# Summing the squares with one whole-array product a round, and holding one GpSimd piece until the last feed-forward split

## The edit

The sum of squares of a round is now one product: a 128 by 128 stationary of ones in float32r times two columns, one for the gate and up weights, one for the down weights of the round before, where before there was one product of a 128 by 1 stationary for each of the two. A product of plain float32 shows as two instructions in the trace. The two sums land in two columns of the PSUM bank, the comparison writes two bfloat16 flags, and these are read together as one 32-bit integer. Since the operands have to be float32r, ScalarE copies each sum of squares to a second tensor once it is written, and the product waits for that copy. On GpSimd the third of the three low pieces of the next key and query weights, and all after it, waits for the low part of the hidden values of the last round.

```diff
 
 
         (xt_hi, xt_lo, acc, xn, scaled, raw, rope_sb, mask_sb, identity, small_sb, ds_sb, stats, moments,
-         var_eps, power, rstd, peaks, ones, flags, zeros, table_set) = tensors(
+         var_eps, power, rstd, peaks, rounded, ones, flags, zeros, table_set) = tensors(
             ctx, xt_hi=([P, KB, SEQ], F32R), xt_lo=([P, KB, SEQ], F32R), acc=([P, TILES, HID], F32),
             xn=([P, TILES, HID], F32), scaled=([P, TILES, HID], F32),
             raw=([P, RAW_SLOTS, SLOT_TILES, HID], F32), rope_sb=([P, 2, SEQ], F32),
             mask_sb=([P, 4 * P], F32), identity=([P, P], F32), small_sb=([P, 4 * PAIRS], F32), ds_sb=([P, HID], F32), stats=([P, TILES, 6], F32),
             moments=([P, TILES, 2], F32), var_eps=([P, TILES], F32), power=([P, TILES], F32),
-            rstd=([P, TILES], F32), peaks=([P, 2 * PAIRS], F32), ones=([P, 1], F32),
-            flags=([1, PAIRS + 1], F32), zeros=([P, HID], BF16), table_set=([P, 1], F32))
+            rstd=([P, TILES], F32), peaks=([P, 2 * PAIRS + 2], F32), rounded=([P, 2 * PAIRS + 2], F32R), ones=([P, P], F32R),
+            flags=([1, 2 * PAIRS + 2], BF16), zeros=([P, HID], BF16), table_set=([P, 1], F32))
 
         with ExitStack() as ff:
             gu_hi, gu_lo, d_hi, d_lo, gated, h32, h_hi, h_lo = tensors(
...
         xt_ready, xt_hi_done, xt_lo_done = sem("xt_ready"), sem("xt_hi_done"), sem("xt_lo_done")
         gu_hi_done, d_hi_done, ff_lo_done = sem("gu_hi_done"), sem("d_hi_done"), sem("ff_lo_done")
 
+        peak_summed = [sem(f"{part}_peak_summed") for part in ("gu", "d")]
         peak_done = [sem(f"{part}_peak_done") for part in ("gu", "d")]
         ones_set, squares_summed, flag_done = sem("ones_set"), sem("squares_summed"), sem("flag_done")
         gate_ready, up_ready, silu_done, h32_done = sem("gate_ready"), sem("up_ready"), sem("silu_done"), sem("h32_done")
...
                 engine.wait_ge(proj_ready, UNITS * KV_HEADS)
             else:
                 engine.wait_ge(wo_ready, TILES * (n - 1))
+
+        def peak_at(r, which):
+
+            return 2 * r + 3 * which
+
+        def flag_of(r):
+
+            return flags[0:1, 2 * r:2 * r + 2].bitcast(I32)
 
         def unit_bank(u):
             heads = 1 if u == KEYS else 2
...
             def sum_squares(r):
 
 
+
                 parts = [(0, r)] * (r < PAIRS) + [(1, r - 1)] * (r > 0)
                 for which, of in parts:
                     pe.wait_ge(peak_done[which], of + 1)
                 if r > 0:
 
                     pe.wait_ge(flag_done, r)
-                for n, (which, of) in enumerate(parts):
-                    mm = nc.tensor.matmul(bank[FLAG_BANK][0:1, r:r + 1], ones[:], peaks[:, 2 * of + which:2 * of + which + 1],
-                                          start=n == 0, stop=n == len(parts) - 1)
-                mm.then_inc(squares_summed, 1)
+                nc.tensor.matmul(bank[FLAG_BANK][:, 2 * r:2 * r + 2], ones[:], rounded[:, 2 * r:2 * r + 2],
+                                 start=True, stop=True).then_inc(squares_summed, 1)
 
             def by_flag(r, work):
 
                 pe.wait_ge(flag_done, r + 1)
-                large_ones = pe.value_load(flags[0:1, r:r + 1].bitcast(I32))
+                large_ones = pe.value_load(flag_of(r))
                 with pe.If_ne(pe.to_reg(large_ones), 0):
                     work(r, True)
                 with pe.Else():
...
                 if r > 0:
 
                     act.wait_ge(peak_done[which], r)
+                else:
+                    act.wait_ge(ones_set, 1)
                 first, last = (0, GU_TILES) if which == 0 else (GU_TILES, SLOT_TILES)
                 src = integers(r, first, last)
                 nc.scalar.activation(squares[which][:, 0:(last - first) * HID], src.rearrange("p t c -> p (t c)"),
-                                     ACT.Square, accum_out=peaks[:, 2 * r + which:2 * r + which + 1]
-                                     ).then_inc(peak_done[which], 1)
+                                     ACT.Square, accum_out=peaks[:, peak_at(r, which):peak_at(r, which) + 1]
+                                     ).then_inc(peak_summed[which], 1)
+
+                act.wait_ge(peak_summed[which], r + 1)
+                nc.scalar.activation(rounded[:, peak_at(r, which):peak_at(r, which) + 1],
+                                     peaks[:, peak_at(r, which):peak_at(r, which) + 1], ACT.Copy).then_inc(peak_done[which], 1)
 
             def silu(r):
                 act.wait_ge(small_loaded, 16)
...
 
             def compare(r):
                 dve.wait_ge(squares_summed, r + 1)
-                nc.vector.tensor_scalar(flags[:, r:r + 1], bank[FLAG_BANK][0:1, r:r + 1], EXACT_SQUARES, None,
+                nc.vector.tensor_scalar(flags[:, 2 * r:2 * r + 2], bank[FLAG_BANK][0:1, 2 * r:2 * r + 2], EXACT_SQUARES, None,
                                         ALU.is_ge).then_inc(flag_done, 1)
 
             def low_if_large(r):
 
                 dve.wait_ge(flag_done, r + 1)
-                large_ones = dve.value_load(flags[0:1, r:r + 1].bitcast(I32))
+                large_ones = dve.value_load(flag_of(r))
                 with dve.If_ne(dve.to_reg(large_ones), 0):
 
                     if r >= 2:
...
             pool.wait_ge(identity_cleared, 1)
             nc.gpsimd.affine_select(identity[:], identity[:], [[-1, P]], ALU.not_equal, 1.0, base=0,
                                     channel_multiplier=1).then_inc(identity_set, 1)
-            nc.gpsimd.memset(ones[:], 1.0).then_inc(ones_set, 1)
+            nc.gpsimd.memset(f32(ones[:]), 1.0)
+            nc.gpsimd.memset(f32(rounded[:]), 0.0).then_inc(ones_set, 1)
             pool.wait_ge(power_set, 1)
             for t in range(TILES):
                 pool.wait_ge(eps_added, t + 1)
...
 
             for u in range(UNITS):
                 times_sin(u)
-            for u in range(UNITS):
-                piece_low("qk", 1, u)
+            piece_low("qk", 1, KEYS)
+            piece_low("qk", 1, QUERIES_A)
+
+            pool.wait_ge(h_lo_done, PAIRS)
+            piece_low("qk", 1, QUERIES_B)
             for piece in range(2):
                 piece_low("v", 1, piece)
             pool.wait_ge(tables_loaded, 32)
```

## What the kernel has to compute

```python
xn = _layernorm(x, axis=-1)
x = x + attention(xn, wq, wk, wv, wo) + feed_forward(xn, gate_t, up_t, down_t, gate_s, up_s, down_s)

# attention: 32 query heads, 8 key/value heads of 128, rotary positions,
# a sliding window of 128 over 256 tokens, softmax, product with wo
# feed_forward, with integer weights drawn from -1, 0, 1 and 1792 hidden units:
gate_out = x_flat @ (gate_t.astype(float32) * gate_s[:, None]).T
up_out = x_flat @ (up_t.astype(float32) * up_s[:, None]).T
hidden = silu(gate_out) * up_out
out_flat = hidden @ (down_t.astype(float32) * down_s[:, None]).T
```

## Where the time went without the edit

| | before |
|---|---|
| median of 3 runs | 216.09 us (215.85 to 216.37) |
| the profiled execution, its own time | 215.96 us |
| its span, slowest core (core 1) | 214.1 us, granted clock 0.984 |
| span of the other cores 0, 2, 3, 4, 5, 6, 7 | 212.8, 212.8, 211.4, 211.1, 210.6, 213.1, 212.3 us |
| granted clock of those cores | 0.991, 0.992, 1.000, 1.000, 1.000, 0.991, 0.990 |
| core 1, granted clock from 69.00 to 72.30 us | 0.57 |
| core 1, TensorE busy from 67.00 to 69.00 us | 0.06 us of 2.00 |
| busy share of TensorE, VectorE, ScalarE, GpSimd | 96%, 73%, 63%, 60% |

### Its profile

How to read it: one execution, slowest core, us unless ns; L and a number is a source line. 1 busy time by engine, 2 the same in 40 slices (tenths; PEclk the granted TensorE clock), 3 DMA queues, 4 the chain that set the end, 5 groups by cost and what they waited for, 6 DMA issues and landing times.

```text
span 214.1 us, 3882 instructions; the slowest of 8 cores (210.6 to 214.1 us)
## 1 busy us (share of the span) xinstructions
PE 205.8 (96%) x1359; PEld 184.2 (86%) x1359; DVE 155.5 (73%) x405; ACT 134.3 (63%) x304; POOL 129.5 (60%) x85
## 2 busy tenths in 40 slices
PE   7699999999996999999999999999999999999994
PEld 2498888999985898899899899899889989989784
DVE  2757577876667788799599579849939958985642
ACT  2459688778795738586666556838557655754620
POOL 1406000000089476999799798798798979759610
PEclk9799999999999699999999999999999999999999
DMA  5999999999646990182065047018205500000002
GB/s 134 257 339 323 330 359 321 341 276 194 213 148 235 287 335 2 34 315 95 3 224 220 0 153 292 0 31 314 100 0 196 201 2 2 3 0 0 0 3 98
DMA packets 6790, 34.12 MB, mean 159 GB/s; under 512 B 880, under 2 KB 1392, under 8 KB 3824
## 3 DMA queue, kind: packets, MB, share of 16 engines
q1 hardware_dynamic: 6768, 33.83, 47.6%
HBM read 33.31 MB, written 0.52 MB: 158 GB/s over the span
## 4 chain that ended last, share of the span: by engine, by line
PE 93%; DVE 3%; DMA 2%; issue 1%; POOL 0%; ACT 0%; SPq 0%; DVEq 0%
PE bank L501 27%; PE bank L597 19%; PE bank L409 12%; PE bank L375 11%; PE bank L438 7%; PE bank L567 3%; PE bank L553 3%; PE bank L545 3%; DMA acc<-x 2%; PE bank L569 2%; PE bank L575 2%; DVE h_lo L864 1%; PE bank L420 1%; PE bank L577 1%; PE bank L382 1%
## 5 line engine op out<-in xcount | busy, mean ns | idle before, releaser
L1088 POOL TENSOR_TENSOR qk_lo<-raw,qk_hi 128x1024 fp32r<-128x1024 f32 (+1 forms) x23 | 47.6, 2086 | 38.8 <-ACT qk_hi L700 38.8
L409 PE MATMUL bank<-xt_hi,gu_hi 128*128 128x256 f32 x112 | 27.7, 287 | 0.0
L501 PE MATMUL bank<-xt_hi,qk_hi 128*128 128x256 f32 x160 | 26.8, 291 | 0.0
L501 PE MATMUL bank<-xt_lo,qk_hi 128*128 128x256 f32 x160 | 25.3, 280 | 0.0
L501 PE MATMUL bank<-xt_hi,qk_lo 128*128 128x256 f32 x160 | 25.2, 279 | 0.0
L409 PE MATMUL bank<-xt_lo,gu_hi 128*128 128x256 f32 x98 | 23.6, 279 | 0.0
L501 PEld LDWEIGHTS bank<-xt_hi,qk_hi 128*128 128x128 f32 x160 | 22.6, 195 | 0.7 <-issue 0.3
L957 DVE TENSOR_TENSOR at_lo<-bank,at_hi 128x512 fp32r<-128x512 f32 x16 | 11.0, 688 | 15.6 <-ACT at_hi L745 15.6
L735 ACT ACTIVATE s_late<-s_late,negmax 128x128 f32<-128x128 f32 x32 | 12.6, 395 | 14.9 <-DVE negmax L934 14.9
L700 ACT ACTIVATE qk_hi<-raw 128x1024 fp32r<-128x1024 f32 (+1 forms) x23 | 21.0, 925 | 1.5 <-PE bank L501 1.5
L501 PEld LDWEIGHTS bank<-xt_lo,qk_hi 128*128 128x128 f32 x160 | 21.8, 190 | 0.0
(11 more groups left out here) (164 smaller groups left out, 549.6 us busy)
## 6 DMA issues: line engine op xcount, KB each, us to landing
raw<-qk SPq DMA_DIRECT2D x7, 1280.0 KB, 6.7
raw<-wo SPq DMA_DIRECT2D x8, 1024.0 KB, 5.7
raw<-gate_up SPq DMA_DIRECT2D x7, 1024.0 KB, 12.7
raw<-down SPq DMA_DIRECT2D x7, 512.0 KB, 13.5
raw<-qk SPq DMA_DIRECT2D x5, 256.0 KB, 6.1
raw<-wv SPq DMA_DIRECT2D x2, 512.0 KB, 10.2
raw<-wv SPq DMA_DIRECT2D x1, 1024.0 KB, 5.9
acc<-x SPq DMA_DIRECT2D x2, 256.0 KB, 3.6
```

The lines of the kernel that those rows point to most:

```text
L409: nc.tensor.matmul(ff_bank(r, which)[:, f * SEQ:(f + 1) * SEQ], gu_hi[:, r % 2, 2 * which + f, kb * P:(kb + 1) * P], x_part[:, kb, :], sta ...
L501: mm = nc.tensor.matmul(unit_bank(u)[:, h, :], w[:, tile, kb * P:(kb + 1) * P], x_part[:, kb, :], start=(n, kb) == (0, 0), stop=(n, kb) == ...
L1088: nc.gpsimd.tensor_tensor(lo[:, tiles, :], raw[:, slot_of((kind, n)), tiles, :], f32(hi[:, tiles, :]), ALU.subtract).then_inc(w_lo_done[ki ...
```

## Forecast, written ahead of the run

The prediction took TensorE to bound the feed-forward rounds and summed 2.0 + 1.8 + 0.3 - 2.0 = 2.1 us less, 214.0 us. Its range was 211.6 to 216.3 us, with faster at 0.73, within 0.2% at 0.11, slower at 0.16.

## Measured

Change in run time: -0.63%.

| | before | after |
|---|---|---|
| median | 216.08 us (215.85 to 216.37, 4 runs) | 214.31 us (214.06 to 214.56, 4 runs) |
| ratio | | 0.9937, 95% interval 0.9908 to 0.9966 |
| profiled execution | 215.96 us | 214.06 us |
| spans of the cores | 210.6 to 214.1 us | 211.4 to 212.3 us |
| granted clock of the cores | 0.984 to 1.000 | 0.999 to 1.000 |

The change made the kernel faster: by 0.6% as the ratio gives it, by 1.8 us (0.8%) as the two medians give it. The spans already say how: the slowest core gained 1.8 us (214.1 to 212.3), while cores 3, 4 and 5, which had run at full clock before, gained nothing (211.4, 211.1 and 210.6 before; 211.5, 211.5 and 211.7 after).

A forecast was written before the change was run, and what follows sets the result against it.

The forecast's parts named there:

- h_lo back to 0.69 us, 2.0 us less: End of the feed-forward rounds: with GpSimd held, the last h_lo takes 0.69 us, not 2.71; minus 2.0 us on every core.
- Slow cores get their clock back, 1.8 us: Last down products: a shorter TensorE wait, about 1.4 us, can give back another 1.8 us on slow cores; clock recovery uncertain.
- One product saves 0.2 us a round, which is not seen: TensorE in the rounds: one whole product might save 0.2 us a round, 1.5 us in all, mostly not seen.
- Copies on ScalarE, 0.20 to 0.25 us each, some 2 us at the end: ScalarE in the rounds: 14 small copies, 0.2 to 0.25 us each, move last-round SiLU and h_lo some 2 us later.
- the sum itself: Whole kernel: the terms 2.0 + 1.8 + 0.3 - 2.0 add up to 2.1 us less, 214.0 us.
- GpSimd's held pieces come in time, with under 1 us to spare: GpSimd behind the hold: the held pieces still come before TensorE needs them, with under 1 us to spare.

## Review

### Why the time fell, and where the prediction held

**Main cause.** The measured 1.8 us come from TensorE's clock. In the kernel before, TensorE idles 2.0 us ahead of the last down products, because VectorE's h_lo, the low part of the last hidden values, stands 2 us behind a GpSimd piece. In the profiled execution five of the eight cores had a granted clock of 0.79 from 66 to 74 us, right behind that wait, and 1.00 in the rounds ahead of it. Over 19 executions the mean granted clock was lower in 70 of 152 cores, by a fall there or elsewhere, and such a core has a median span of 212.75 us, 1.5 us over one at full clock. Every one of these executions had at least two fallen cores, and the slowest core makes the time. With the change h_lo takes 0.69 us, the wait is 1.3 us, and 6 of 32 cores fell. A core at full clock did not gain: 211.2 us before, 211.55 after. The fall does not come with every wait of 2.0 us: cores 3, 4 and 5 waited as long and kept their clock. That a shorter wait makes it rare is what the counts show (46% and 49% of the cores with a wait of 1.9 to 2.0 us, 6% to 19% with 1.3 us or less); why one core falls and another does not stays open.

**h_lo back to 0.69 us, 2.0 us less.** The prediction gave this to the hold on GpSimd, the wait that keeps its third low piece back until h_lo is done. The size was right. With the hold alone the kernel took 212.4 us, with hardly a wait left (0.01 us on seven cores). But inside the whole change the hold earns nothing: with the new sum of squares alone, and GpSimd not held, h_lo took 0.73 us too, and the time was 214.0 us, because h_lo had moved from 0.20 us behind GpSimd's piece to 0.14 us before it. The likely cause, the delay by the copies, was not tried by itself. The prediction did not see that the order would turn.

**Slow cores get their clock back, 1.8 us.** It expected a wait of 1.4 us and left open whether the clock would stay up. The wait was 1.3 us and it mostly did. On core 1 the down products went from 3.43 to 2.06 us. The prediction had set 3.43 against the 1.85 us of earlier rounds; the last eight take 2.06 us at full clock, so the fall cost 1.4 us there and 0.2 us in the projection behind them (7.22 against 7.01). Core 1, the slowest of the profiled execution before, had also lost time at its start: the granted clock was 0.81 there from 5 to 14 us, and its first gate product came at 23.5 us, against 21.6 to 22.1 on the others. That is part of the 2.7 to 3.5 us by which the prediction found cores 3, 4 and 5 shorter. The change does nothing for it, and such a fall can come back in any execution.

**One product saves 0.2 us a round, which is not seen.** Right for the saving. From the last product ahead of the small ones to the second behind them it was 0.60 us, now 0.35; with two normal steps of 0.12 us taken off, 0.37 became 0.11. TensorE then waits at the branch. Once the copies are out of the way it is seen in part: with the tensors at the same addresses, SiLU of the last round started 38.85 us after the first gate product without the copies, against 39.54 us in the kernel before with its tensors shifted alike, 0.7 us earlier.

**Copies on ScalarE, 0.20 to 0.25 us each, some 2 us at the end.** Right. One takes 0.23 us. With the copies taken out of the changed kernel, the last down products started 1.6 us earlier (45.0 to 43.4 us after the first gate product, mean of the eight cores), the mean span fell by 1.8 us, and the time was 213.0 us. From the kernel before to the changed one, where the one product gives some of it back, SiLU of the last round moved from 39.2 to 40.9 us, 1.7 us later, and h_lo by 1.3 us (42.9 to 44.2). So the freed 2.0 us were not eaten whole: the last down products start 0.7 us earlier (45.7 to 45.0 us).

**The step that failed is the sum itself, which had no term for the addresses.** It was 2.0 + 1.8 + 0.3 - 2.0 = 2.1 us less, so 0.3 us less on a core at full clock and 1.8 us by the clock. The new tensors push every later one by 544 bytes, and each of the projections of 60 products goes from 7.01 to 7.19 us, the value products from 5.60 to 5.47. From the first projection behind the rounds on that is 6 * 0.18 + 0.20 - 0.13 = 1.15 us (the second projection goes from 7.30 to 7.50) more on a core at full clock. With the same shift and no other edit the kernel before took 1.3 us more; with the shift made up to 4096 bytes the changed kernel had 7.01 us and a mean span 1.4 us shorter. So on a full core 0.7 us earlier at the down products and 1.15 us later in attention leave about 0.4 us more, not 0.3 us less, and that is what the spans show. The clock must then have given back about 2.1 us of the slowest core where 1.8 was forecast (by difference: 1.8 us measured and 0.35 us more on a full core). The forecast of 214.0 us landed close to 214.3 with one term missing and another too small, which is in part luck.

**GpSimd's held pieces come in time, with under 1 us to spare.** Right: none of TensorE's waits behind the rounds is for them. The held piece itself has more room, it ends at 70.0 us on core 1 and TensorE takes it from 74.9 us on; the tight one is the division of the early scores behind it, which ends at 76.8 us and is taken at 77.2.

### What to carry to other kernels

Where one engine waits behind another for a port, look at which starts first and by how much: here a shift of 0.34 us, which came with new instructions on other engines, removed a 2 us stall, and a wait that fixes the order makes that safe. Take the parts of a change one by one: the wait on GpSimd alone gives 3.4 us, the whole change 1.8. And when new small tensors are allocated ahead of large ones, compare the mean time of untouched matmuls before and after; an unused tensor that restores the old offsets is a cheap test and a cheap repair.

### What the runs showed of the hardware

- The place of tensors in SBUF changed the pace of float32r matmuls with 256 columns by up to 2.6%: 60 products took 7.01, 7.12 or 7.19 us with the stationary shifted by 4096, 640 or 544 bytes against its place in the kernel before, where they took 7.01, and the moving operand unmoved. For value products with 512 columns, where the moving operand moves and the stationary stays, it goes the other way: 5.60, 5.62 and 5.47 us. Which bits of the address matter, and whether the load of the stationary or the moving operand is held up, was not tried; nor was one tensor shifted by itself, so a part of the other engines' tensors in it is not excluded. The Trainium skill, "TensorE: Matmul & The Clock Gate", section "Step-by-step: what each phase is for", says that TensorE reads the moving operand and the next weights through two independent ports. No run here shows which of the two reads slows down, so that is neither borne out nor contradicted.
- A ScalarE copy of one element a partition took 0.20 us, and one that needs an accumulator just written cost 0.23 us of ScalarE's time in sequence.
- Two small products with a stationary of one column, four instructions in all, cost TensorE 0.37 us; one with 128 columns and two moving columns cost 0.11 us in float32r.
- A VectorE instruction of 0.69 us that subtracts two SBUF tensors took 2.70 us when GpSimd had started on SBUF 0.20 us before it, and 0.73 us when it started 0.14 us before GpSimd.
- A wait of TensorE of 1.9 to 2.0 us goes with a fallen mean clock in 46% and 49% of the cores, one of 1.3 us or less in 6% to 19%; cores of one execution with the same wait differ.
